# Second layer's expert routing and its shared expert: from two stages in a row to one stage with interleaved instructions

## The chip, the cores and the metric

The kernel runs on one core of a Trainium2 chip. The metric is the device time of one execution in microseconds (us). The core's engines run side by side and meet only through semaphores: TensorE (PE in the profile's rows; PEld are its weight loads), VectorE (DVE), ScalarE (ACT), GpSimd (POOL) and SyncE (SP), which here only issues DMA transfers.

## The reference, cut to what matters

The reference is a model of two layers. What matters here is the feed-forward part of the second, on 2 sequences of 2048 tokens with 256 channels (N = 4096 tokens) and 16 experts:

```python
cap = int(s * F_C / e)                                   # 2048 * 2 / 16 = 256
logits = jnp.einsum('bsd,ed->bse', hidden_states, gate_w)
scores = jax.nn.softmax(logits, axis=-1).transpose(0, 2, 1)
topk_w, topk_idx = jax.lax.top_k(scores, cap)
...
gs = jnp.einsum('bsd,fd->bsf', hidden_states, Ws_g)
us = jnp.einsum('bsd,fd->bsf', hidden_states, Ws_u)
shared = jnp.einsum('bsf,df->bsd', jax.nn.gelu(gs, approximate=False) * us, Ws_d)
return out + shared
```

Each expert picks the 256 tokens of each sequence that score highest for it. The routed experts then work on their tokens (that sum is `out`). One shared expert, with 512 hidden channels, works on all tokens. The choice of tokens and the shared expert need nothing of each other; both read the normalized tokens `hidden_states`.

## The kernel before

The program is a row of stages (`Phase`). A stage has its own tiles and semaphores, gives each engine a list of instructions that it runs in the order written, and ends in a barrier of all engines; nothing of the next stage starts before it. All order is written out by hand with `wait_ge` and `then_inc`; no scheduler moves anything. The last three stages are `topk` (`topk_routing_phase`), `shared` (`shared_phase`) and `moe1` (`moe_phase`, the routed experts). Their tiles are called `topk_...`, `shared_...` and `moe_...` in the rows.

**topk.** SP loads the tokens (`xnT`, 4 MB), the gate's weights and an identity matrix. TensorE makes the logits (L311), VectorE and ScalarE the softmax, TensorE turns the scores to 32 rows (sequence by expert) of 2048 tokens (L316), and VectorE copies them to `rows` (L344). Then VectorE runs `capacity // 8` = 32 rounds, each over the whole 32x2048 tile: the eight largest of every row (L350), their places (L351), and a copy in which these eight are replaced by -1 (L352), from which the next round starts. `link` makes an instruction raise VectorE's own semaphore and wait for it, since the next one reads its result. In the end TensorE turns the lists back (L321, L322) and SP stores them.

**shared.** SP loads `xnT` again, the shared expert's weights and `acc` (the layer's running sum, 4 MB). The 4096 tokens are 8 blocks of 512, and for each block there are four steps, 32 in all. For a step TensorE makes two products of 128 hidden channels by 512 tokens (L617; one for the gelu, one to multiply with, a "pair" below), into two of four PSUM banks. ScalarE takes the gelu of the first (L647), and VectorE multiplies it with the second into `hT` (L666, a "gated product" below). After four steps TensorE makes the block's four output products (L628), and VectorE adds each to `acc` (L657, an "add" below). TensorE's own list runs one block of pairs ahead of the output products; how far it may run ahead within the banks is set by one line, where `j` counts the products (two a step):

```python
if j >= 4:
    pe.wait_ge(hT_ready, (j - 2) // 2)
```

With `j` = 2p for pair p, the wait is for p - 1 gated products, which is the one of step p - 2. An output product further waits until the add that used its bank before it is done (`summed`). When all 32 adds are done SP stores `acc` to the output, and the stage ends when that has landed.

**moe1** loads the two lists that `topk` stored, gathers tokens by them with GpSimd, and adds into the output with GpSimd's DMA.

Of the kernel before, what the change touches and what calls it, by code (L numbers as in the profile page):

```python
# [270 lines left out]
def topk_routing_phase(nc, tag, xnT_d, wgT_d, cst, list_out, w_out, capacity):  # L271


    NTB = S // P
    R = B * E
    with Phase(nc, tag) as ph:
        xnT = ph.sb("xnT", [P, KT, N])
        wg = ph.sb("wg", [P, KT, E])
        ident = ph.sb("ident", [P, P])
        gate = ph.sb("gate", [P, NTB, B, E])  # L280
        stat = ph.sb("stat", [P, NTB, B])
        rows = ph.sb("rows", [R, S])
        top = ph.sb("top", [R, capacity])
        where = ph.sb("where", [R, capacity], U32)
        wheref = ph.sb("wheref", [R, capacity])
        listed = ph.sb("listed", [P, B, E, capacity // P], I32)
        score = ph.sb("score", [P, B, E, capacity // P])
        work = [ph.sb(f"work{i}", [R, S]) for i in range(2)]
        ps = ph.ps(banks=8)
        loaded, dve = ph.sem("loaded"), ph.sem("dve")  # L290
        logits_ready, shifted, exped = ph.sem("logits_ready"), ph.sem("shifted"), ph.sem("exped")
        gate_ready, turned, kept_ready, back = ph.sem("gate_ready"), ph.sem("turned"), ph.sem("kept_ready"), ph.sem("back")
        w_ready, stored = ph.sem("w_ready"), ph.sem("stored")
        with ph.block() as block:

            @block.sync
            def _(sp):
                for dst, src in ((xnT, halves_of(xnT_d)), (wg, halves_of(wgT_d)), (ident, cst["ident"])):
                    sp.dma_start(dst[:], src).then_inc(loaded, 16)
                sp.wait_ge(w_ready, B + 1)  # L300
                sp.dma_start(list_out, listed[:].rearrange("p b e c -> p (b e c)")).then_inc(stored, 16)
                sp.dma_start(w_out, score[:].rearrange("p b e c -> p (b e c)")).then_inc(stored, 16)
                sp.wait_ge(stored, 32)

            @block.tensor
            def _(pe):
                pe.wait_ge(loaded, 48)
                for n in range(NT):
                    b, m = divmod(n, NTB)
                    for k in range(KT):  # L310
                        mm = pe.matmul(ps[:, 0, (m * B + b) * E:(m * B + b + 1) * E], xnT[:, k, n * P:(n + 1) * P],  # L311
                                       wg[:, k, :], start=(k == 0), stop=(k == KT - 1))
                mm.then_inc(logits_ready, 1)
                pe.wait_ge(gate_ready, 1)
                for m in range(NTB):
                    mm = pe.transpose(ps[0:R, 1 + m // 4, (m % 4) * P:(m % 4 + 1) * P],  # L316
                                      gate[:, m, :, :].rearrange("p b e -> p (b e)"), ident[:, :])
                mm.then_inc(turned, 1)
                pe.wait_ge(kept_ready, 1)
                for c in range(capacity // P):  # L320
                    pe.transpose(ps[:, 6, c * R:(c + 1) * R], wheref[:, c * P:(c + 1) * P], ident[0:R, 0:R])  # L321
                    mm = pe.transpose(ps[:, 6, (2 + c) * R:(3 + c) * R], top[:, c * P:(c + 1) * P], ident[0:R, 0:R])  # L322
                mm.then_inc(back, 1)

            @block.scalar
            def _(act):
                act.wait_ge(shifted, 1)
                act.activation(gate[:], gate[:], ACT.Exp).then_inc(exped, 1)

            @block.vector  # L330
            def _(v):
                link = chain_on(v, dve)
                wide = stat[:, :, :].unsqueeze(3).broadcast_to([P, NTB, B, E])
                logits = ps[:, 0, :].rearrange("p (m b e) -> p m b e", b=B, e=E)
                v.wait_ge(logits_ready, 1)
                link(v.reduce_max(stat[:], logits, AX.X))
                v.tensor_tensor(gate[:], logits, wide, ALU.subtract).then_inc(shifted, 1)
                v.wait_ge(exped, 1)
                link(v.reduce_sum(stat[:], gate[:], AX.X))
                link(v.reciprocal(stat[:], stat[:]))  # L340
                v.tensor_tensor(gate[:], gate[:], wide, ALU.mult).then_inc(gate_ready, 1)
                v.wait_ge(turned, 1)
                turned_rows = ps[0:R, 1:5, :].rearrange("r a b -> r (a b)")
                link(v.tensor_copy(rows[:, :], turned_rows))  # L344
                src = rows

                for i in range(capacity // 8):
                    dst = work[i % 2]
                    eight = slice(8 * i, 8 * i + 8)
                    link(v.max(top[:, eight], src[:, :]))  # L350
                    v.max_index(where[:, eight], top[:, eight], src[:, :])  # L351
                    link(v.match_replace(dst[:, :], top[:, eight], src[:, :], -1.0))  # L352
                    src = dst
                v.tensor_copy(wheref[:, :], where[:, :]).then_inc(kept_ready, 1)
                v.wait_ge(back, 1)
                half = lambda i: ps[:, 6, i * 2 * R:(i + 1) * 2 * R].rearrange("p (c b e) -> p b e c", b=B, e=E)
                for b in range(B):
                    v.tensor_scalar(listed[:, b], half(0)[:, b], float(b * S), None, ALU.add).then_inc(w_ready, 1)
                v.tensor_copy(score[:], half(1)).then_inc(w_ready, 1)


# [221 lines left out]
def shared_phase(nc, tag, xnT_d, w_in_d, w_out_d, acc_d, out_d, F):  # L583

    FT = F // P
    W = 2 * F
    HT = W // P
    with Phase(nc, tag) as ph:
        xnT = ph.sb("xnT", [P, KT, N])
        acc = ph.sb("acc", [P, NT, D])  # L590
# [5 lines left out]
        loaded, stored, hid, gelu_ready, hT_ready, prod, summed = (ph.sem(n) for n in (  # L596
            "loaded", "stored", "hid", "gelu_ready", "hT_ready", "prod", "summed"))
        with ph.block() as block:

            @block.sync  # L600
            def _(sp):
                for dst, src in ((xnT, halves_of(xnT_d)), (win, halves_of(w_in_d)),
                                 (wout, w_out_d.rearrange("(k p) f -> p k f", p=P)), (acc, tiles_of(acc_d))):
                    sp.dma_start(dst[:], src).then_inc(loaded, 16)
                sp.wait_ge(summed, NT)
                sp.dma_start(tiles_of(out_d), acc[:]).then_inc(stored, 16)
                sp.wait_ge(stored, 16)

            @block.tensor
            def _(pe):  # L610
# [21 lines left out]
                pe.wait_ge(loaded, 64)  # L632
                first(0)
                for i in range(NB):
                    if i + 1 < NB:
                        first(i + 1)
                    second(i)

            @block.scalar
            def _(act):  # L640
                for i in range(NB):
                    for f in range(FT):
                        j = i * HT + 2 * f
                        act.wait_ge(hid, j + 1)
                        if j >= 4:
                            act.wait_ge(hT_ready, j // 2 - 1)
                        act.activation(gelu[:, f % 2, :], ps[:, j % 4, :], ACT.Gelu).then_inc(gelu_ready, 1)  # L647

            @block.vector
            def _(v):  # L650
                v.wait_ge(loaded, 64)

                def add_up(i):
                    for t in range(4):
                        n = 4 * i + t
                        v.wait_ge(prod, n + 1)
                        v.tensor_tensor(acc[:, n, :], ps[:, 4 + t, 0:D], acc[:, n, :], ALU.add).then_inc(summed, 1)  # L657

                for i in range(NB):
                    for f in range(FT):  # L660
                        j = i * HT + 2 * f
                        v.wait_ge(hid, j + 2)
                        v.wait_ge(gelu_ready, i * FT + f + 1)
                        if f == 0 and i >= 2:
                            v.wait_ge(prod, (i - 1) * 4)
                        v.tensor_tensor(hT[i % 2][:, f, :], gelu[:, f % 2, :], ps[:, (j + 1) % 4, :], ALU.mult).then_inc(hT_ready, 1)  # L666
                    if i:
                        add_up(i - 1)
                add_up(NB - 1)
# [1861 lines left out]
```

## Time and profile before

| | us |
|---|---|
| median of 3 runs | 5409.02 |
| lowest and highest run | 5404.99, 5413.31 |
| the profiled execution, its time | 5413.81 |
| the profiled execution, its span in the trace | 5412.0 |
| busy in that span: PE, DVE, ACT, POOL | 3800.1, 2703.5, 1847.0, 1769.3 |

The shares of busy time are averages over stages that have little to do with one another; what a change in one stage is worth is read in that stage. Times in rows are from the span's start. Durations below are those of the profiled execution, which is 4.8 us above the median.

### The profile page before, as it was taken

How to read it: one execution, taken by the hardware profiler on the slowest of the kernel's cores; microseconds unless marked ns; L12 is line 12 of the kernel's file. 1: busy time of each engine (PE TensorE's matmuls, PEld its weight loads, DVE VectorE, ACT ScalarE, POOL GpSimd, SP SyncE). 2: the span in 40 equal slices, each digit the busy share in tenths (PEclk: the TensorE clock that was granted, in tenths of full speed). 3: DMA queues.
4: the chain of work that ended last, by engine and by line, in shares of the span. 5: the costliest groups of instructions: out<-in, count | busy, mean ns of one | idle time of the engine just before them, and what ended most of it. 6: DMA issues, size and time to landing. Idle time of an engine off the chain costs nothing. (4 is left out here: it accounts for less than half of the span.)

```text
span 5412.0 us, 70023 instructions
## 1 busy us (share of the span) xinstructions
PE 3800.1 (70%) x22220; PEld 2198.4 (41%) x22220; DVE 2703.5 (50%) x3974; ACT 1847.0 (34%) x3142; POOL 1769.3 (33%) x2443
## 2 busy tenths in 40 slices
PE   3676775655287054999999999999999642048998
PEld 2236665424275023444444444444444222024554
DVE  3725611774100434666666666666666565941111
ACT  0312221111011021666666666666666400000111
POOL 0000100220201101666666666666666400000333
PEclk7867775766599577999999999999999865569999
DMA  4034358211443546766666666666666411021333
GB/s 135 31 110 108 104 131 256 69 49 48 147 155 116 172 154 224 228 215 212 210 212 208 212 208 212 208 214 214 214 210 217 152 44 63 0 74 57 104 101 81
DMA packets 551099, 795.80 MB, mean 147 GB/s; under 512 B 101937, under 2 KB 444494, under 8 KB 547163
## 3 DMA queue, kind: packets, MB, share of 16 engines
q1 hardware_dynamic: 504809, 713.70, 41.3%
q10 hardware_dynamic: 30610, 52.86, 3.8%
q0 software_dynamic: 15360, 25.00, 2.2%
q8 instruction: 197, 3.23, 0.3%
q14 instruction: 123, 1.01, 0.1%
HBM read 451.27 MB, written 339.53 MB: 146 GB/s over the span
## 5 line engine op out<-in xcount | busy, mean ns | idle before, releaser
L2122 ACT ACTIVATE att_PT<-att_ps 128x512 f32<-128x512 f32 x2048 | 1177.4, 596 | 699.6 <-PE att_ps L2065 643.9
L2065 PE MATMUL att_ps<-att_Q,att_K 105*128 105x512 bf16 (+7 forms) x2048 | 699.1, 349 | 142.1 <-ACT att_PT L2122 107.2
L2172 DVE TENSOR_REDUCE att_mh<-att_ps 128x1 f32<-128x768 f32 (+6 forms) x832 | 525.6, 657 | 392.1 <-PE att_ps L2044 384.5
L2166 DVE TENSOR_REDUCE att_mh<-att_ps 128x1 f32<-128x1024 f32 x448 | 547.6, 1222 | 269.6 <-PE att_ps L2044 268.9
L2044 PE MATMUL att_ps<-att_K,att_Q 111*128 111x512 bf16 (+7 forms) x2752 | 678.0, 330 | 1.7 <-DMA att_band<-att_sheared 1.7
L2074 PE MATMUL att_ps<-att_PT,att_V 128*32 128x512 f32 x4096 | 566.1, 626 | 0.8 <-ACT att_PT L2122 0.8
L2266 POOL TENSOR_TENSOR att_stage<-att_stage,att_one 128x256 f32<-128x256 f32 x512 | 313.4, 612 | 581.8 <-ACT att_stage L2138 562.3
L2065 PEld LDWEIGHTS att_ps<-att_Q,att_K 105*128 105x128 bf16 (+1 forms) x2048 | 202.7, 99 | 649.0 <-ACT att_PT L2122 525.4
L2237 POOL TENSOR_TENSOR att_near<-att_near,att_nm 128x384 f32<-128x384 f32 (+1 forms) x512 | 398.1, 799 | 0.0
L514 PE MATMUL moe_ps<-moe_xT,moe_win 128*128 128x256 f32 (+1 forms) x1024 | 345.5, 497 | 44.7 <-ACT moe_xT L538 44.7
L2138 ACT COPY att_stage<-att_ps 128x512 f32<-128x512 f32 x512 | 298.1, 582 | 51.0 <-PE att_ps L2019 50.9
L2060 PE MATMUL att_ps<-att_ident,att_near 128*128 128x128 f32 x1472 | 294.5, 286 | 6.9 <-ACT att_PT L2122 6.8
L456 POOL DMA_INDIRECT moe_xd<-xn,moe_lists x64 | 61.9, 968 | 725.6 <-DMA moe_score<-score 704.3
L2044 PEld LDWEIGHTS att_ps<-att_K,att_Q 105*128 105x128 bf16 (+1 forms) x2752 | 267.3, 99 | 70.4 <-issue 3.6
L2040 PE MATMUL att_ps<-att_ident,att_band 128*128 128x128 f32 x1472 | 284.4, 279 | 7.4 <-DMA att_band<-att_sheared 5.6
L2175 DVE CUSTOM_DVE_ANT_0 att_near<-att_ps,att_band 128x384 f32<-128x384 f32 (+2 forms) x576 | 281.4, 489 | 0.0
L514 PEld LDWEIGHTS moe_ps<-moe_xT,moe_win 128*128 128x128 f32 x1024 | 196.3, 194 | 182.2 <-issue 126.0
L2060 PEld LDWEIGHTS att_ps<-att_ident,att_near 128*128 128x128 f32 x1472 | 175.1, 141 | 191.6 <-ACT att_PT L2122 147.7
L523 PE MATMUL moe_ps<-moe_wout,moe_hT 128*128 128x256 f32 x1024 | 229.4, 383 | 26.1 <-DVE moe_hT L565 14.1
L2040 PEld LDWEIGHTS att_ps<-att_ident,att_band 128*128 128x128 f32 x1472 | 197.8, 144 | 67.8 <-issue 16.0
L523 PEld LDWEIGHTS moe_ps<-moe_wout,moe_hT 128*128 128x128 f32 x1024 | 192.3, 190 | 70.0 <-issue 30.3
L1534 POOL TENSOR_TENSOR mix_sq<-mix_br 128x2048 f32<-128x2048 f32 x20 | 72.0, 3599 | 405.3 <-DMA mix_br<-vtok 350.3
(331 smaller groups left out, 5556.0 us busy)
## 6 DMA issues: line engine op xcount, KB each, us to landing
att_band<-att_sheared SPq DMA_DIRECT2D x512, 384.0 KB, 4.1
att_sheared<-att_stage SPq DMA_DIRECT2D x475, 384.0 KB, 2.9
moe_win<-in_l_w SPq DMA_DIRECT2D x32, 1024.0 KB, 5.2
att_sheared<-att_stage SPq DMA_DIRECT2D x37, 512.0 KB, 3.7
moe_wout<-in_l_w SPq DMA_DIRECT2D x16, 1024.0 KB, 8.6
att_Q<-q ACTq DMA_DIRECT2D x186, 64.0 KB, 3.9
att_K<-k ACTq DMA_DIRECT2D x186, 64.0 KB, 3.7
fir_band<-in_fir_bands ACTq DMA_DIRECT2D x16, 576.0 KB, 8.5
```

The source lines that it names most:

```text
L514: mm = pe.matmul(ps[:, 2 + j % 4, i * rows:(i + 1) * rows], win[p][:, k, f * P:(f + 1) * P], xT[p][:, k, :], start=(k == 0), stop=(k == KT ...
L523: mm = pe.matmul(ps[:, 6 + t // 2, (t % 2) * D:(t % 2 + 1) * D], hT[p][:, f, t * P:(t + 1) * P], wout[p][:, f, :], start=(f == 0), stop=(f ...
L2040: pe.matmul(bank[:, (j - j0) * P:(j - j0 + 1) * P], band[:, j, 1, near_cols(j, i)], ident[:], start=(t == 0), stop=False, is_transpose=True)
L2044: mm = pe.matmul(bank[:, lo * P:hi * P], Q[b][0:rows, i * P:(i + 1) * P], K[b][0:rows, (j0 + lo) * P:(j0 + hi) * P], start=not adds, stop= ...
L2060: mm = pe.transpose(bank[:, (i - 4 * q) * P:(i - 4 * q + 1) * P], near[:, i, near_cols(i, j)], ident[:])
L2065: mm = pe.matmul(bank[:, lo * P:hi * P], K[p][0:rows, j * P:(j + 1) * P], Q[p][0:rows, (4 * q + lo) * P:(4 * q + hi) * P], start=True, sto ...
L2074: mm = pe.matmul(ps[32 * x:32 * x + 32, 6, :], V[p][:, j, :], PT[:, (4 * g + x) % PTS, :], start=(g % 4 == 0), stop=(g % 4 == 3), tile_pos ...
L2122: act.activation(PT[:, n % PTS, :], ps[:, 4 + n % 2, :], ACT.Exp, scale=SCALE).then_inc(sem["pt"], 1)
L2166: v.reduce_max(mh[:, i, at:at + 1], cols_of(lo, hi), AX.X).then_inc(sem["sc_max"], 1)
L2172: v.reduce_max(mh[:, i, at:at + 1], cols_of(x, y), AX.X)
L2237: ins = gp.tensor_tensor(near[:, i, lo:hi], near[:, i, lo:hi], nm[:, i:i + 1].broadcast_to([P, hi - lo]), ALU.add)
L2266: gp.tensor_tensor(dst, src, one[:].unsqueeze(2).broadcast_to([P, 2, P]), ALU.mult).then_inc(sem["filled"], 1)
```

## The change

The two stages become one, `topk_shared_phase`. It has both stages' tiles, loads `xnT` once, and keeps TensorE's order: logits, turn of the scores, pairs, output products. On VectorE each of the 32 rounds is followed by one gated product of the shared expert, and from the seventh round on (`LATER` = 6) by one add as well; six adds are left for the end. The last round leaves out its replacement, which nothing reads. The logits and the turned scores now use PSUM banks 4 to 7, so TensorE waits for `rows_ready` before the first output product. SP has one list of loads with two semaphores (`routing_in`, `shared_in`), and issues the store of the output ahead of the stores of the lists.

```diff
-def topk_routing_phase(nc, tag, xnT_d, wgT_d, cst, list_out, w_out, capacity):
...
-def shared_phase(nc, tag, xnT_d, w_in_d, w_out_d, acc_d, out_d, F):
...
+def topk_shared_phase(nc, tag, xnT_d, wgT_d, cst, list_out, w_out, capacity, w_in_d, w_out_d, acc_d, out_d, F):
...
+    ROUNDS, LATER = capacity // 8, 6
...
+                for dst, src in ((xnT, halves_of(xnT_d)), (wg, halves_of(wgT_d)), (ident, cst["ident"])):
+                    sp.dma_start(dst[:], src).then_inc(routing_in, 16)
+                for dst, src in ((win, halves_of(w_in_d)), (wout, w_out_d.rearrange("(k p) f -> p k f", p=P)), (acc, tiles_of(acc_d))):
+                    sp.dma_start(dst[:], src).then_inc(shared_in, 16)
                 sp.wait_ge(summed, NT)
                 sp.dma_start(tiles_of(out_d), acc[:]).then_inc(stored, 16)
-                sp.wait_ge(stored, 16)
+                sp.wait_ge(lists_ready, B + 1)
+                sp.dma_start(list_out, listed[:].rearrange("p b e c -> p (b e c)")).then_inc(stored, 16)
+                sp.dma_start(w_out, score[:].rearrange("p b e c -> p (b e c)")).then_inc(stored, 16)
+                sp.wait_ge(stored, 48)
...
+                mm.then_inc(turned, 1)
+                pe.wait_ge(shared_in, 48)
                 first(0)
+                pe.wait_ge(rows_ready, 1)
                 for i in range(NB):
                     if i + 1 < NB:
                         first(i + 1)
                     second(i)
+                pe.wait_ge(kept_ready, 1)
+                pe.wait_ge(summed, NT)
...
+                def gated(i, f):
+                    j = i * HT + 2 * f
+                    v.wait_ge(hid, j + 2)
+                    v.wait_ge(gelu_ready, i * FT + f + 1)
+                    if f == 0 and i >= 2:
+                        v.wait_ge(prod, (i - 1) * 4)
+                    v.tensor_tensor(hT[i % 2][:, f, :], gelu[:, f % 2, :], ps[:, (j + 1) % 4, :], ALU.mult).then_inc(hT_ready, 1)
+
+                def add_up(n):
+                    v.wait_ge(prod, n + 1)
+                    v.tensor_tensor(acc[:, n, :], ps[:, 4 + n % 4, 0:D], acc[:, n, :], ALU.add).then_inc(summed, 1)
...
+                v.wait_ge(rows_ready, 1)
+                v.wait_ge(shared_in, 48)
+                src = rows
+                for s in range(ROUNDS):
+                    i, f = divmod(s, ROUNDS // NB)
+                    eight = slice(8 * s, 8 * s + 8)
+                    link(v.max(top[:, eight], src[:, :]))
+                    find = v.max_index(where[:, eight], top[:, eight], src[:, :])
+                    if s + 1 < ROUNDS:
+                        link(v.match_replace(work[s % 2][:, :], top[:, eight], src[:, :], -1.0))
+                        src = work[s % 2]
+                    else:
+                        link(find)
+                    gated(i, f)
+                    if s >= LATER:
+                        add_up(s - LATER)
+                v.tensor_copy(wheref[:, :], where[:, :]).then_inc(kept_ready, 1)
+                for n in range(ROUNDS - LATER, NT):
+                    add_up(n)
...
-    topk_routing_phase(nc, "topk", xn1T, a["l1_gateT"], a, lists, score, cap1)
     flat_out = out.rearrange("b s d -> (b s) d")
-    shared_phase(nc, "shared", xn1T, a["l1_w1"][E], a["l1_w2"][E], x2, flat_out, a["l1_w2"].shape[1])
+    topk_shared_phase(nc, "topk", xn1T, a["l1_gateT"], a, lists, score, cap1, a["l1_w1"][E], a["l1_w2"][E], x2, flat_out, a["l1_w2"].shape[1])
```

The functions `first` and `second` on TensorE and ScalarE's list of gelus are those of `shared_phase`, unchanged.

How the orders stand, engine by engine (a row is line, operation, output and inputs, shape, and how many in a row). VectorE before, from the last round to the second block's adds:

```order
L350 MAX topk_top<-topk_work 32x8
L351 MAX_INDEX topk_where<-topk_top,topk_work 32x8
L352 MATCH_REPLACE topk_work<-topk_top,topk_work 32x2048
L354 CAST topk_wheref<-topk_where 32x256
...
L666 TENSOR_TENSOR shared_hT<-shared_gelu,shared_ps 128x512 x8
L657 TENSOR_TENSOR shared_acc<-shared_ps,shared_acc 128x256 x4
```

VectorE of the change: one round with its gated product, then the last two rounds and the end:

```order
L637 MAX topk_top<-topk_work 32x8
L638 MAX_INDEX topk_where<-topk_top,topk_work 32x8
L640 MATCH_REPLACE topk_work<-topk_top,topk_work 32x2048
L614 TENSOR_TENSOR topk_hT<-topk_gelu,topk_ps 128x512
L618 TENSOR_TENSOR topk_acc<-topk_ps,topk_acc 128x256
L637 MAX topk_top<-topk_work 32x8
L638 MAX_INDEX topk_where<-topk_top,topk_work 32x8
L614 TENSOR_TENSOR topk_hT<-topk_gelu,topk_ps 128x512
L618 TENSOR_TENSOR topk_acc<-topk_ps,topk_acc 128x256
L647 CAST topk_wheref<-topk_where 32x256
L618 TENSOR_TENSOR topk_acc<-topk_ps,topk_acc 128x256 x6
```

All 32 gated products and 26 of the 32 adds have moved from behind the rounds to between them. TensorE before, from the turn of the scores:

```order
L316 MATMUL topk_ps<-topk_ident,topk_gate 32x128 x16
L321 MATMUL topk_ps<-topk_ident,topk_wheref 128x32
L322 MATMUL topk_ps<-topk_ident,topk_top 128x32
...
L617 MATMUL shared_ps<-shared_xnT,shared_win 128x512 x32
L628 MATMUL shared_ps<-shared_wout,shared_hT 128x256 x16
```

and of the change:

```order
L575 MATMUL topk_ps<-topk_ident,topk_gate 32x128 x16
L551 MATMUL topk_ps<-topk_xnT,topk_win 128x512 x32
L562 MATMUL topk_ps<-topk_wout,topk_hT 128x256 x16
L551 MATMUL topk_ps<-topk_xnT,topk_win 128x512 x16
...
L562 MATMUL topk_ps<-topk_wout,topk_hT 128x256 x32
L588 MATMUL topk_ps<-topk_ident,topk_wheref 128x32
```

The shared expert's products now stand between the turn of the scores and the turn of the lists, which was directly behind the rounds.

## Rows read from the trace of the kernel before

**Rows 1.** Busy us by stretch: PE, PEld, DVE, ACT, POOL, PEclk, DMA share, GB/s.
```profile
4555.80:4778.40 222.60, 0.00 (x0) 0.00 (x0) 220.37 (x162) 0.00 (x0) 0.00 (x0) 0.50 0.00 0
4778.40:4811.40 33.00, 0.64 (x4) 0.50 (x4) 0.69 (x4) 1.28 (x1) 0.00 (x0) 0.50 0.85 304
4811.40:4980.30 168.90, 168.41 (x512) 98.49 (x512) 35.58 (x64) 19.10 (x32) 0.00 (x0) 0.98 0.00 0
```

**Rows 2.** Timeline of VectorE: first round's start, second round's start, last round's end (start, us).
```profile
4555.85 2.28 DVE L350 MAX8 topk_top<-topk_rows 32x8 f32<-32x2048 f32 x1
...
4562.80 2.28 DVE L350 MAX8 topk_top<-topk_work 32x8 f32<-32x2048 f32 x1
...
4776.08 2.26 DVE L352 MATCH_REPLACE8 topk_work<-topk_top,topk_work 32x2048 f32<-32x2048 f32 x1
4778.38 0.28 DVE L354 CAST topk_wheref<-topk_where 32x256 f32<-32x256 uint32 x1
```

**Rows 3.** Timeline: the shared stage's first product, last add, its store, the next stage.
```profile
4811.46 0.50 PEld L617 LDWEIGHTS shared_ps<-shared_xnT,shared_win 128*128 128x128 f32 x2 [32.24 <-DMA shared_acc<-x]
...
4979.91 0.42 DVE L657 TENSOR_TENSOR shared_acc<-shared_ps,shared_acc 128x256 f32<-128x256 f32 x1 [1.30 <-PE shared_ps L628]
4980.36 0.38 SPq L606 DMA_DIRECT2D out<-shared_acc  x1
4994.69 0.35 SPq L417 DMA_DIRECT2D moe_ident<-in_ident  x1
```

**Rows 4.** Groups of instructions in the shared stage: busy us, mean ns, idle before.
```profile
L617 PE MATMUL shared_ps<-shared_xnT,shared_win 128*128 128x512 f32 x256 | 114.1, 606 | 32.1 <-DMA shared_acc<-x 32.1
...
L666 DVE TENSOR_TENSOR shared_hT<-shared_gelu,shared_ps 128x512 f32<-128x512 f32 x32 | 22.0, 688 | 125.1 <-PE shared_ps L617 125.1
L647 ACT ACTIVATE shared_gelu<-shared_ps 128x512 f32<-128x512 f32 x32 | 19.1, 597 | 162.0 <-PE shared_ps L617 162.0
L657 DVE TENSOR_TENSOR shared_acc<-shared_ps,shared_acc 128x256 f32<-128x256 f32 x32 | 13.6, 425 | 39.8 <-PE shared_ps L628 39.8
```

**Rows 5.** Timeline of TensorE's weight loads: spacing of the pairs' products.
```profile
4812.47 0.34 PEld L617 LDWEIGHTS shared_ps<-shared_xnT,shared_win 128*128 128x128 f32 x1 [0.52 <-issue]
4813.32 0.34 PEld L617 LDWEIGHTS shared_ps<-shared_xnT,shared_win 128*128 128x128 f32 x1 [0.52 <-issue]
...
4818.02 0.19 PEld L617 LDWEIGHTS shared_ps<-shared_xnT,shared_win 128*128 128x128 f32 x1 [0.24 <-issue]
4818.45 0.19 PEld L617 LDWEIGHTS shared_ps<-shared_xnT,shared_win 128*128 128x128 f32 x1 [0.24 <-issue]
```

**Rows 6.** Timeline: one block's output products on TensorE.
```profile
4842.05 7.07 PE L628 MATMUL shared_ps<-shared_wout,shared_hT 128*128 128x256 f32 x32
```

**Rows 7.** Busy us by stretch, as in rows 1: idle and busy TensorE.
```profile
454.00:459.40 5.40, 0.04 (x2) 0.07 (x2) 4.99 (x16) 0.50 (x1) 0.00 (x0) 0.62 0.04 9
459.40:463.00 3.60, 2.19 (x17) 1.93 (x18) 2.47 (x3) 0.00 (x0) 0.00 (x0) 0.50 0.62 181
...
1493.60:1630.00 136.40, 118.28 (x544) 100.17 (x544) 5.53 (x8) 23.20 (x39) 0.00 (x0) 1.00 0.45 153
4811.40:4817.60 6.20, 6.14 (x8) 2.53 (x9) 0.00 (x0) 0.60 (x1) 0.00 (x0) 0.50 0.00 0
4817.60:4980.00 162.40, 162.27 (x506) 95.96 (x504) 35.28 (x64) 18.51 (x31) 0.00 (x0) 1.00 0.00 0
```

**Rows 8.** The chain of waits: a VectorE wait that is already met.
```profile
5075.12 0.04 DVEq L564
5075.16 0.04 issue
```

**Rows 9.** DMA issues of the two stages: KB each, median us to landing.
```profile
topk_xnT<-xn1T SPq DMA_DIRECT2D x1, 4096.0 KB, 12.0
...
shared_xnT<-xn1T SPq DMA_DIRECT2D x1, 4096.0 KB, 12.8
...
shared_acc<-x SPq DMA_DIRECT2D x1, 4096.0 KB, 27.4
```

More of the change, by code:

```diff
@@ L268, in _ @@
                 v.tensor_scalar(slot[:], place[:], float(E * capacity), None, ALU.add).then_inc(w_ready, 1)
-def topk_routing_phase(nc, tag, xnT_d, wgT_d, cst, list_out, w_out, capacity):
[L274 to L359, printed above, removed]
@@ L580, in _ @@
                     v.tensor_tensor(X[:], X[:], gate[:].unsqueeze(2).broadcast_to([P, NT, D]), ALU.mult).then_inc(weighted, 1)
-def shared_phase(nc, tag, xnT_d, w_in_d, w_out_d, acc_d, out_d, F):
+def topk_shared_phase(nc, tag, xnT_d, wgT_d, cst, list_out, w_out, capacity, w_in_d, w_out_d, acc_d, out_d, F):
+    NTB = S // P
+    R = B * E
     FT = F // P
@@ L587, in shared_phase @@
     HT = W // P
+    ROUNDS, LATER = capacity // 8, 6
     with Phase(nc, tag) as ph:
         xnT = ph.sb("xnT", [P, KT, N])
+        wg = ph.sb("wg", [P, KT, E])
+        ident = ph.sb("ident", [P, P])
+        gate = ph.sb("gate", [P, NTB, B, E])
+        stat = ph.sb("stat", [P, NTB, B])
+        rows = ph.sb("rows", [R, S])
+        top = ph.sb("top", [R, capacity])
+        where = ph.sb("where", [R, capacity], U32)
+        wheref = ph.sb("wheref", [R, capacity])
+        listed = ph.sb("listed", [P, B, E, capacity // P], I32)
+        score = ph.sb("score", [P, B, E, capacity // P])
+        work = [ph.sb(f"work{i}", [R, S]) for i in range(2)]
         acc = ph.sb("acc", [P, NT, D])
@@ L595, in shared_phase @@
         ps = ph.ps()
-        loaded, stored, hid, gelu_ready, hT_ready, prod, summed = (ph.sem(n) for n in (
-            "loaded", "stored", "hid", "gelu_ready", "hT_ready", "prod", "summed"))
+        (routing_in, shared_in, dve, logits_ready, shifted, exped, gate_ready, turned, rows_ready, kept_ready, back, lists_ready, stored,
+         hid, gelu_ready, hT_ready, prod, summed) = (ph.sem(n) for n in (
+            "routing_in", "shared_in", "dve", "logits_ready", "shifted", "exped", "gate_ready", "turned", "rows_ready", "kept_ready", "back",
+            "lists_ready", "stored", "hid", "gelu_ready", "hT_ready", "prod", "summed"))
         with ph.block() as block:
@@ L630, in second @@
                         mm.then_inc(prod, 1)
-                pe.wait_ge(loaded, 64)
+                pe.wait_ge(routing_in, 48)
+                for n in range(NT):
+                    b, m = divmod(n, NTB)
+                    for k in range(KT):
+                        mm = pe.matmul(ps[:, 4, (m * B + b) * E:(m * B + b + 1) * E], xnT[:, k, n * P:(n + 1) * P],
+                                       wg[:, k, :], start=(k == 0), stop=(k == KT - 1))
+                mm.then_inc(logits_ready, 1)
+                pe.wait_ge(gate_ready, 1)
+                for m in range(NTB):
+                    mm = pe.transpose(ps[0:R, 4 + m // 4, (m % 4) * P:(m % 4 + 1) * P],
+                                      gate[:, m, :, :].rearrange("p b e -> p (b e)"), ident[:, :])
+                mm.then_inc(turned, 1)
+                pe.wait_ge(shared_in, 48)
                 first(0)
+                pe.wait_ge(rows_ready, 1)
                 for i in range(NB):
@@ L637, in _ @@
                     second(i)
+                pe.wait_ge(kept_ready, 1)
+                pe.wait_ge(summed, NT)
+                for c in range(capacity // P):
+                    pe.transpose(ps[:, 4, c * R:(c + 1) * R], wheref[:, c * P:(c + 1) * P], ident[0:R, 0:R])
+                    mm = pe.transpose(ps[:, 4, (2 + c) * R:(3 + c) * R], top[:, c * P:(c + 1) * P], ident[0:R, 0:R])
+                mm.then_inc(back, 1)
             @block.scalar
             def _(act):
+                act.wait_ge(shifted, 1)
+                act.activation(gate[:], gate[:], ACT.Exp).then_inc(exped, 1)
                 for i in range(NB):
@@ L650, in _ @@
             def _(v):
[L651 to L668, printed above, removed]
@@ L669, in _ @@
-                add_up(NB - 1)
+                link = chain_on(v, dve)
+                def gated(i, f):
[8 more added lines that the diff above has]
+                    v.tensor_tensor(acc[:, n, :], ps[:, 4 + n % 4, 0:D], acc[:, n, :], ALU.add).then_inc(summed, 1)
@@ new lines, in _ @@
+                wide = stat[:, :, :].unsqueeze(3).broadcast_to([P, NTB, B, E])
+                logits = ps[:, 4, :].rearrange("p (m b e) -> p m b e", b=B, e=E)
+                v.wait_ge(logits_ready, 1)
+                link(v.reduce_max(stat[:], logits, AX.X))
+                v.tensor_tensor(gate[:], logits, wide, ALU.subtract).then_inc(shifted, 1)
+                v.wait_ge(exped, 1)
+                link(v.reduce_sum(stat[:], gate[:], AX.X))
+                link(v.reciprocal(stat[:], stat[:]))
@@ new lines, in _ @@
+                v.tensor_tensor(gate[:], gate[:], wide, ALU.mult).then_inc(gate_ready, 1)
+                v.wait_ge(turned, 1)
+                v.tensor_copy(rows[:, :], ps[0:R, 4:8, :].rearrange("r a b -> r (a b)")).then_inc(rows_ready, 1)
+                v.wait_ge(rows_ready, 1)
[14 more added lines that the diff above has]
+                        add_up(s - LATER)
@@ new lines, in _ @@
+                v.tensor_copy(wheref[:, :], where[:, :]).then_inc(kept_ready, 1)
+                for n in range(ROUNDS - LATER, NT):
+                    add_up(n)
+                v.wait_ge(back, 1)
+                half = lambda i: ps[:, 4, i * 2 * R:(i + 1) * 2 * R].rearrange("p (c b e) -> p b e c", b=B, e=E)
+                for b in range(B):
+                    v.tensor_scalar(listed[:, b], half(0)[:, b], float(b * S), None, ALU.add).then_inc(lists_ready, 1)
+                v.tensor_copy(score[:], half(1)).then_inc(lists_ready, 1)
```

3 lines of the change are left out of this document (removed).

## The prediction

> **What bounds the kernel now.** The stages are parted by barriers, so I read each by itself. First the busy time by stretch [rows 1]. In the rounds (222.6 us) VectorE is busy for 220.37 us and TensorE for nothing. In the shared stage (168.9 us) TensorE is busy for 168.41 us and VectorE for 35.58 us. Between them lie 33.0 us in which no engine works to speak of: barrier, and loads at 304 GB/s. So one stage is VectorE's, one is TensorE's, and neither engine does more than wait in the other's. The timeline gives the ends: first round at 4555.85 [rows 2], last add from 4979.91 to 4980.33, `acc` stored from 4980.36, next stage from 4994.69 [rows 3]. The stretch that the change rewrites is 4980.33 - 4555.85 = **424.5 us**. Before it and behind it the same work stays.
>
> **What VectorE has to do in the new stage.** The engine runs its list in order, so its time is a sum, if nothing that it waits for is late.
> - Rounds: (4778.38 - 4555.85) / 32 = 6.954 us each with their own gaps [rows 2], 222.5 us for 32. The last replacement goes: 4778.38 - 4776.08 = 2.3 us. Left: 220.2 us.
> - 32 gated products at 0.688 us [rows 4]. Each has waits of its own for TensorE and ScalarE. A wait of VectorE that is already met shows as 0.04 us, and as much again before the next instruction [rows 8]. I add 0.08 us: 0.77 us, 24.6 us in all. Bounds: no added wait (22.0 us), and 0.08 us for each of three waits (29.7 us).
> - 25 adds between the rounds before the last gated product, 0.425 us [rows 4] and 0.04 us for the wait: 11.5 us (10.6 to 12.6).
> - Together 220.2 + 24.6 + 11.5 = 256.3 us to the end of the last gated product.
> - Tail: the last block's four output products wait for that gated product. They take 7.07 us at the full clock [rows 6], 14.1 us at half. TensorE has stood idle for some us by then, so I take 8.5 us. The last add and its wait are 0.5 us. The 26th add, the cast of the list and the first of the last six adds lie under these products; the turn of the lists is behind them and lies under the store of `acc`, 14.3 us with its barrier [rows 3].
>
> Sum: 256.3 + 8.5 + 0.5 = **265.3 us** against 424.5 us, **159.2 us less**. All of the shared stage's products, the 33.0 us between the stages and the second load of `xnT` go under VectorE's list.
>
> **What is late by design.** The new loads of weights and `acc` stand behind the routing loads in SP's queue. Today `xnT` lands 12.0 us after its issue in the routing stage, and 12.8 us in the shared stage, where 5.5 MB stand behind it and `acc`, at the end, lands after 27.4 us [rows 9]. So transfers land about in order of issue, and the start slips by the difference, 0.8 us; the bound above is that all land together, 27.4 - 12.0 = 15.4 us. The shared loads need some 28 us from the start of the stage, while the first round starts some 50 us after it, so VectorE's and TensorE's waits for them cost nothing. The stores of the two lists now stand behind that of `acc` in SP's queue: 64 KB at the 304 GB/s of the load stretch [rows 1] are 0.2 us, and I take 0.5 us. Net saving: 159.2 - 0.8 - 0.5 = **157.9 us**.
>
> **Is TensorE on time?** This is the step on which the sum hangs. A pair is 8 of the profile's products (256 over 32 steps [rows 4]). Their spacing is 0.43 us at the full clock, 0.85 us at half [rows 5]: 3.43 or 6.84 us a pair. A block is four pairs and its output products: 4 x 3.43 + 7.07 = 20.8 us at 2.4 GHz, 4 x 6.84 + 14.14 = 41.5 us at 1.2. VectorE's four rounds with four gated products and four adds are 4 x (6.954 + 0.77 + 0.46) = 32.7 us. So the clock decides.
>
> By the line `(j - 2) // 2` pair p may start when gated product p - 2 is done, more than a round (8.2 us) and another round's three scans before it is needed. Three rounds of four hold one pair alone: 6.84 us at half clock and 0.6 us of gelu [rows 4] fit. The tight place is the fourth: pair, then output products, and the first add of that block comes 8.2 us after TensorE may begin. At the full clock it is ready after 3.43 + 1.77 = 5.2 us; at half after 6.84 + 3.53 = 10.4 us, 2.2 us late. The rows give something between. Idle TensorE (0.04 us busy in 5.4) is followed by a clock at half [rows 7]. With products back to back it was at half for 6.2 us, then at 1.00 to the end of the stage; and in a stretch of 136 us where it was busy for 118, it stayed at 1.00 [rows 7]. After a pair at full clock TensorE idles for 8.2 - 3.4 = 4.8 us, so I expect most pairs to start at half and the burst of pair and output products to rise within itself: 6.2 us at half is 6.2 / 6.84 of the pair, the rest takes 0.3 us, the first output product 1.77 us: 8.3 us, against 8.2. I book 0 for it, with 2.2 us for each of seven blocks (15 us) as the bound.
>
> A rule of the Trainium skill speaks against this change. TensorE: Matmul & The Clock Gate, section on HAM oscillation, tells of a matmul kernel whose short bursts, parted by waits, each began at the throttled clock again, so that every burst paid. The drop in the rows above agrees. Taken for every product of the stage, it is the second rival below, some 66 us more than my sum.
>
> **Rivals.**
> 1. *Late in every block*: the burst stays at half through the first output product. 7 x 2.2 us and a tail of 14.1 us: 15 + 6 = 21 us, about 5272 us. For it: the drop of the clock in idle stretches [rows 7]. Against: TensorE's rise after 6.2 us.
> 2. *TensorE at half clock throughout becomes the bound*: 8 x 41.5 = 332 us in place of 265, 5317 us. For it: every pause. Against: at half clock TensorE would have no pauses left (41.5 against 32.7 us a block), and products without pauses are just what ran at 1.00 from 4817.6 on [rows 7]. It contradicts itself.
> 3. *Slower than before*: the lookahead does not hold, and a pair starts only when the gated product of the step right before is done. VectorE then waits in every round, which decides from 159 / 32 = 5.0 us a round on. A pair held back until the round's scans are done and run at half costs 6.84 + 0.6 = 7.4 us a round, 238 us, so 5251 + 238 = 5489 us. Against it: the wait line and four banks allow two pairs ahead, and in the shared stage VectorE waited for TensorE since TensorE was the slower one [rows 4], not since it was held back.
> 4. *No change*: the rounds' scans run slower beside TensorE and ScalarE by as much as is saved, 158 / 32 = 4.9 us a round, and the time stays at 5409 us. Nothing in the rows shows VectorE slowed by them: its gated product kept 0.688 us with both busy [rows 4].
>
> **How the numbers follow.** The profiled execution took 5413.8 us, so after the change 5413.8 - 157.9 = 5255.9; on the median of the runs, 4.8 us lower, 5409.0 - 157.9 = **5251 us**, which I predict. Chances: my sum within its small bounds 0.74 (5242 to 5262), rival 1 0.18 (5262 to 5280), rival 2 0.05, rival 3 0.02, rival 4 0.01. Below: no added waits is 3.5 us less, a tail at full clock 1.4 us, run to run 4 us (lowest against median): 5242. Above: three waits a product 6 us, rival 1's 21 us: 5278. With rivals 2 to 4 outside, 5242 to 5278 holds most; I allow for a late start that I have not seen. A change of under 0.2% (11 us) is about what a measurement of this kernel can't tell from none. Faster 0.97, same 0.01, slower 0.02.
>
> **What would show it.** Right: one stage in place of two; VectorE busy for over 95% from the first round to the last gated product, some 256 us; rounds 7.7 us apart at first and 8.2 us from the seventh; TensorE at 60 to 75% with a granted clock between 0.5 and 1; the scans at 2.26 to 2.28 us as before; 14 us from last add to the next stage; that stage as long as before. Wrong: VectorE's idle time before adds or gated products put down to TensorE (rivals 1 to 3, by its size and TensorE's clock); scans over 2.3 us (rival 4); a first round more than 1 us later after the stage's start (loads that share the queue).

## The result, and the profile after

The changed kernel took 5240.9 us, median of four runs (5219.9 to 5254.6), beside 5407.0 for the kernel before; the ratio is 0.9688, with a 95% interval of 0.9662 to 0.9715. Timed again later it was 5234.7 beside 5412.1, 0.9679 (0.9654 to 0.9704). I had forecast 5251 in a range of 5242 to 5278. The sign was right and so, within 5%, was the size of the saving (157.9 us forecast, 166.1 between the medians), but both medians lie under the range, by 1.1 and 7.3 us. Single runs of one kernel differ by more than that (35 us here), so by how much the range was missed is in part chance. The trace shows the error more plainly than the totals do, since the stage's own length hardly scatters: from its first load to the next stage's first transfer the two stages took 489.5 us, and the one takes 322.5 us, 167.0 us less, where I had 157.9.

The first view is the busy time by stretch, from the first round to the last gated product and from there to the last add (columns as in [rows 1]):

```profile
4530.10:4777.80 247.70, 185.71 (x476) 96.45 (x474) 245.51 (x216) 18.78 (x32) 0.00 (x0) 0.90 0.00 0
4777.80:4786.90 9.10, 8.57 (x32) 7.01 (x32) 2.90 (x9) 0.00 (x0) 0.00 (x0) 0.84 0.00 0
```

VectorE is busy for 245.51 of 247.70 us, and TensorE for 185.71 of them; in [rows 1] each had a stretch of its own. The granted clock is 0.90 on average. The groups of instructions in the stage (mean ns, idle time before):

```profile
L637 DVE MAX8 topk_top<-topk_work 32x8 f32<-32x2048 f32 x31 | 70.4, 2273 | 0.0
...
L614 DVE TENSOR_TENSOR topk_hT<-topk_gelu,topk_ps 128x512 f32<-128x512 f32 x32 | 22.0, 688 | 1.1
...
L618 DVE TENSOR_TENSOR topk_acc<-topk_ps,topk_acc 128x256 f32<-128x256 f32 x32 | 13.3, 417 | 6.2 <-PE topk_ps L562 6.2
```

The search kept its 2.27 us and the gated product its 0.688 us, as in [rows 2, 4]. From the first round on, VectorE waits for TensorE's products only in front of the last four adds. In the list of waits this is the first row (us in total, number of times, longest us):

```profile
DVE topk_acc L618 <- PE topk_ps L562: 6.2, 4, 2.3
```

The timeline of VectorE shows where my sum was off: first a round without an add, then a place with one.

```profile
4542.31 2.26 DVE L640 MATCH_REPLACE8 topk_work<-topk_top,topk_work 32x2048 f32<-32x2048 f32 x1
4544.60 0.69 DVE L614 TENSOR_TENSOR topk_hT<-topk_gelu,topk_ps 128x512 f32<-128x512 f32 x1
4545.21 2.28 DVE L637 MAX8 topk_top<-topk_work 32x8 f32<-32x2048 f32 x1
...
4582.35 0.69 DVE L614 TENSOR_TENSOR topk_hT<-topk_gelu,topk_ps 128x512 f32<-128x512 f32 x1
4582.96 0.42 DVE L618 TENSOR_TENSOR topk_acc<-topk_ps,topk_acc 128x256 f32<-128x256 f32 x1
4583.29 2.27 DVE L637 MAX8 topk_top<-topk_work 32x8 f32<-32x2048 f32 x1
```

The gated product starts at 4544.60 and lasts 0.69 us, yet the next search starts 0.61 us after it, before its end; the add of 0.42 us holds the engine for 0.33. I had booked 0.77 and 0.46. The waits in front of the gated product, which were already met, added nothing: it starts 2.29 us after the replacement ahead of it (4542.31), and in the kernel before the next search did the same (4560.51 to 4562.80). At the end of the stage:

```profile
4786.50 0.43 DVE L618 TENSOR_TENSOR topk_acc<-topk_ps,topk_acc 128x256 f32<-128x256 f32 x1 [1.30 <-PE topk_ps L562]
4786.95 0.38 SPq L537 DMA_DIRECT2D out<-topk_acc  x1
...
4787.96 7.46 SPq L539 DMA_DIRECT2D lists<-topk_listed  x1
4795.46 1.26 SPq L540 DMA_DIRECT2D score<-topk_score  x1
4801.73 0.33 SPq L326 DMA_DIRECT2D moe_ident<-in_ident  x1
```

The last gated product ended at 4777.84, so the last output products and adds took 9.1 us; the store and the barrier took 14.8 us, 0.44 us more than in [rows 3].

TensorE's clock, by stretches around one block (columns as in [rows 1]):

```profile
4594.70:4598.80 4.10, 0.01 (x1) 0.00 (x0) 4.07 (x5) 0.00 (x0) 0.00 (x0) 1.00 0.00 0
4598.80:4604.30 5.50, 5.40 (x8) 2.03 (x8) 5.47 (x7) 0.60 (x1) 0.00 (x0) 0.69 0.00 0
4604.30:4606.70 2.40, 0.00 (x0) 0.00 (x0) 2.37 (x3) 0.00 (x0) 0.00 (x0) 0.99 0.00 0
4606.70:4612.00 5.30, 5.26 (x9) 2.35 (x10) 5.26 (x6) 0.60 (x1) 0.00 (x0) 0.68 0.00 0
4612.00:4625.00 13.00, 12.92 (x47) 8.58 (x46) 12.87 (x11) 1.07 (x2) 0.00 (x0) 1.00 0.00 1
```

The first pair shown begins at 1.00 and falls to half clock while it runs; the second is at half from its start and rises within itself (0.69 and 0.68 on average, 5.4 and 5.3 us). The output products and the pair behind them run at 1.00. Two stretches within the first pair show its fall:

```profile
4598.86:4599.60 0.74, 0.74 (x2) 0.48 (x3) 0.74 (x2) 0.00 (x0) 0.00 (x0) 1.00 0.00 0
4599.80:4603.20 3.40, 3.40 (x5) 1.31 (x4) 3.37 (x3) 0.60 (x1) 0.00 (x0) 0.51 0.00 0
```

Other pairs take 3.7 us, at the full clock (1.00), as the one before the next block's output products in the timeline of TensorE:

```profile
4606.74 5.34 PE L551 MATMUL topk_ps<-topk_xnT,topk_win 128*128 128x512 f32 x8 [2.49 <-DVE topk_hT L614]
...
4638.27 3.70 PE L551 MATMUL topk_ps<-topk_xnT,topk_win 128*128 128x512 f32 x8 [2.49 <-DVE topk_hT L614]
```

Of the 21 pairs of the stage that have idle time of TensorE ahead of them, 9 took 3.7 us and 12 took 5.3 to 6.8 us. Of the seven pairs that stand right before a block's output products between the rounds, four took 3.7 us and three 5.3 to 5.4. The first add of none of these blocks waited.

### The profile page after: what moved, and what is told of

It reads as the page before. It is cut to its first block and busy times, and to the rows that moved or that the text cites. A ratio compares the mean times of both kernels' runs of the same rounds, so it can differ in the third digit from the quotient of the medians.

```text
span 5218.0 us, 70004 instructions
## 1 busy us (share of the span) xinstructions
PE 3805.6 (73%) x22220; PEld 2197.8 (42%) x22220; DVE 2695.7 (52%) x3972; ACT 1847.3 (35%) x3142; POOL 1770.7 (34%) x2443
## 5 line engine op out<-in xcount | busy, mean ns | idle before, releaser
L2057 PE MATMUL att_ps<-att_PT,att_V 128*32 128x512 f32 x4096 | 555.0, 614 | 0.8 <-ACT att_PT L2105 0.8
```

What stands on the lines that cost most here:

```text
L2057: mm = pe.matmul(ps[32 * x:32 * x + 32, 6, :], V[p][:, j, :], PT[:, (4 * g + x) % PTS, :], start=(g % 4 == 0), stop=(g % 4 == 3), tile_pos ...
```

## The experiments

The yardstick is the stretch from the first round to the last add (424.5 us before, 256.8 in the changed kernel's first trace, 255.4 in its second) or to the last gated product (247.74 and 247.76), since the totals of single runs scatter by more than the differences at issue. My theory was that the inserted instructions cost less than their busy time, as one that waits for no result of VectorE starts under the end of the one ahead. The rival was that the miss lies in other stages or in scatter.

**Wait for each inserted instruction's own end.**

```diff
                     v.tensor_tensor(hT[i % 2][:, f, :], ..., ALU.mult).then_inc(hT_ready, 1)
+                    v.wait_ge(hT_ready, i * FT + f + 1)
...
                     v.tensor_tensor(acc[:, n, :], ..., ALU.add).then_inc(summed, 1)
+                    v.wait_ge(summed, n + 1)
```

> Each gated product and each add is followed by a wait for its own completion; nothing else changes. Measured by the stretch from the first round to the last add (256.8 us in the changed kernel, 424.5 before). Theory 1 (the 8.6 us that I missed lie in my price of the inserted instructions: one that waits for no result of VectorE starts before the one ahead of it is recorded as ended, so it costs 0.60 and 0.33 us and not 0.77 and 0.46): the next instruction now starts 0.04 us behind the end, gated 0.73, add 0.46 us, 32 x 0.125 + 25 x 0.13 = 7.3 us more, 264 us, and the rounds 8.14 us apart in place of 7.88. Rival (what I missed lies in other stages or in the scatter of the runs, and waits that are met at once are free): 256.8 us, within 1 us.

Measured: 254.8 us to the last gated product, 7.0 us more; 262.5 to the last add, 5.7 us more than in the first trace of the changed kernel and 7.1 more than in the second (the part behind the last gated product took 7.8 us here, for 9.1 and 7.7). The timeline of VectorE:

```profile
4600.75 0.69 DVE L614 TENSOR_TENSOR topk_hT<-topk_gelu,topk_ps 128x512 f32<-128x512 f32 x1
4601.47 0.42 DVE L619 TENSOR_TENSOR topk_acc<-topk_ps,topk_acc 128x256 f32<-128x256 f32 x1
4601.93 2.28 DVE L639 MAX8 topk_top<-topk_work 32x8 f32<-32x2048 f32 x1
```

The steps are now 0.72 and 0.46 us. A wait that is met as soon as the engine is through costs 0.11 to 0.13 us here, in lost overlap more than in idle time. With such waits the stretch comes within 1.5 us of the 256.3 that I had priced.

**The same instructions where VectorE waits for itself anyway.** `later` raises VectorE's semaphore, `settle` waits for it.

```diff
-                    link(v.max(top[:, eight], src[:, :]))
+                    later(v.max(top[:, eight], src[:, :]))
+                    gated(i, f)
+                    settle()
...
-                        link(v.match_replace(work[s % 2][:, :], top[:, eight], src[:, :], -1.0))
+                        later(v.match_replace(work[s % 2][:, :], top[:, eight], src[:, :], -1.0))
...
-                    gated(i, f)
                     if s >= LATER:
                         add_up(s - LATER)
+                    settle()
```

> The gated product moves between a round's search for the eight largest and the search for their places, the add between the replacement and the next round, so that both stand where VectorE waits for its own result. Same work, same count of instructions. Theory 1: each of these two gaps in a round (0.04 us of idle time and 0.09 us of lost overlap) closes, 32 x 0.13 + 26 x 0.13 = 7.5 us less, 249.3 us from the first round to the last add. Rival (a wait that is met at once costs nothing, so its place is indifferent): 256.8 us, within 1 us.

Measured: 247.0 us to the last add, 9.8 less than in the first trace and 8.4 less than in the second, where 7.5 was expected; to the last gated product 238.5, 9.2 less. The timeline of VectorE over one round's end:

```profile
4641.49 2.26 DVE L651 MATCH_REPLACE8 topk_work<-topk_top,topk_work 32x2048 f32<-32x2048 f32 x1
4643.68 0.40 DVE L618 TENSOR_TENSOR topk_acc<-topk_ps,topk_acc 128x256 f32<-128x256 f32 x1
4644.01 2.27 DVE L646 MAX8 topk_top<-topk_work 32x8 f32<-32x2048 f32 x1
4646.21 0.66 DVE L614 TENSOR_TENSOR topk_hT<-topk_gelu,topk_ps 128x512 f32<-128x512 f32 x1
```

The add now starts under the end of the replacement (4643.68 against 4641.49 + 2.26 = 4643.75), the gated product under that of the search. Same work, same count, 7.64 us a round for 7.88. Up to the start of the last round that is 6.7 us; the other 2.5 us are the last round, whose gated product now stands ahead of the search for the places. Both runs went the theory's way by 7 to 9 us, on a stretch that agrees to 0.02 us between two traces of the changed kernel; the rival, which had no change beyond 1 us, is out.

**TensorE one pair less ahead.**

```diff
-                            pe.wait_ge(hT_ready, (j - 2) // 2)
+                            pe.wait_ge(hT_ready, j // 2)
```

> TensorE's pairs wait for one gated product more (j // 2 in place of (j - 2) // 2), so a pair may start only when the gated product of the step right before is done. Theory (the pairs' lookahead is what keeps TensorE on time, and only the block's first add is close): a pair alone still fits under the scans of a round (3.4 to 6.8 against 7.0 us), but each block's pair and first output product now start one round later than the first add wants them: 5.2 us at the full clock to 8.6 us late, seven times, 36 to 60 us more, 293 to 317 us from the first round to the last add. Rival 3 of the prediction by its own price (7.4 us in every round): 495 us. A lookahead that is not needed at all: 257 us.

Measured: 300.9 us, 44 more, inside the 293 to 317 expected. The first row of VectorE's waits, and one of them in the timeline:

```profile
DVE topk_acc L618 <- PE topk_ps L562: 49.6, 11, 8.6
```

```profile
4624.91 0.43 DVE L618 TENSOR_TENSOR topk_acc<-topk_ps,topk_acc 128x256 f32<-128x256 f32 x1 [5.52 <-PE topk_ps L562]
```

All of the loss stands in front of adds, none in front of a gated product: the last four adds wait 4.8 us, and the first adds of seven blocks the other 44.8. So the lookahead matters, at the place that I had called tight; and rival 3's price (7.4 us a round) was wrong, since a pair held back to the round's start still fits under its scans.

**One stage without the interleaving**: rounds first, then all gated products and adds.

```diff
                         link(find)
-                    gated(i, f)
-                    if s >= LATER:
-                        add_up(s - LATER)
...
+                for i in range(NB):
+                    for f in range(FT):
+                        gated(i, f)
+                    for n in range(4 * i - 4, 4 * i):
+                        if n >= 0:
+                            add_up(n)
...
```

> One stage with one set of loads as in the changed kernel, but VectorE runs all its rounds first and all gated products and adds behind them. Theory (the gain is two things, the boundary with its loads, and the overlap of the engines): rounds 220.2 us, then TensorE's 168.4 us of products less the two pairs that it made ahead (3.4 to 6.8 us each), some 158 us and the last add: 379 us from the first round to the last add, so 45 of the 168 us come from the one stage alone and 123 from the interleaving. Rival (most of the gain is the interleaving's in form only, the boundary and the second load being the main cost): under 330 us.

Measured: 383.0 us, where 379 was expected. Its two stretches (columns as in [rows 1]):

```profile
4543.30:4763.50 220.20, 4.92 (x12) 1.90 (x10) 218.00 (x159) 1.00 (x2) 0.00 (x0) 0.52 0.00 0
4763.50:4926.40 162.90, 161.35 (x496) 95.24 (x496) 35.76 (x66) 17.91 (x30) 0.00 (x0) 0.98 0.00 0
```

So 41.5 us of the 167.7 saved in this stretch come from having one stage (the 33.0 us of [rows 1], the last replacement, products made ahead), and 126 us from the interleaving.

**Twice TensorE's pairs.**

```diff
-                        for k in range(KT):
+                        for k in list(range(KT)) * 2:
```

> TensorE makes every pair of the shared expert's products twice into the same banks (the second time overwrites the first with the same values), so its load of pairs doubles; VectorE's list is unchanged. At the full clock a block then takes 8 x 3.43 + 7.07 = 34.5 us on TensorE against 31.5 us (4 x 7.88) on VectorE. Theory (TensorE without pauses runs at the full clock, so that the half clock can't make it the bound): it becomes the bound by some 3 us in each of seven blocks, 278 us from the first round to the last add, with a granted clock of 0.95 or more. Rival 2 of the prediction (TensorE stays at half clock in this stage): 8 x (8 x 6.84 + 14.14) = 551 us.

Measured: 274.4 us, where 278 was expected, with TensorE busy throughout and its clock at 1.00:

```profile
4564.80:4831.50 266.70, 266.12 (x732) 138.82 (x730) 246.19 (x216) 19.10 (x32) 0.00 (x0) 1.00 0.00 0
```

VectorE now waited for 11 adds, 23.1 us in all. TensorE became the bound, and without pauses it ran at 2.4 GHz. Rival 2 contradicts itself as argued.

**Stores by block.**

```diff
-                sp.wait_ge(summed, NT)
-                sp.dma_start(tiles_of(out_d), acc[:]).then_inc(stored, 16)
+                for i in range(NB):
+                    sp.wait_ge(summed, 4 * i + 4)
+                    sp.dma_start(tiles_of(out_d)[:, 4 * i:4 * i + 4, :], acc[:, 4 * i:4 * i + 4, :]).then_inc(stored, 16)
...
```

> SP stores the output in eight pieces, each as soon as its block's four adds are done; the lists are stored behind them. Nothing else changes. Expected: only the last piece (512 KB, 1.5 us at the 347 GB/s of the whole store) and the lists lie behind the last add, so that from the last add to the next stage's first transfer 14.8 us become 4 to 6 us, and the stretch from the first round to the last add stays at 256.8 us, within 1 us. Rival (the stores beside the rounds slow VectorE's or TensorE's work, or the lists' stores wait for their own chain anyway): less than half of the 10 us is gained.

Measured: 4.2 us from the last add to the next stage in place of 14.8, and 247.7 us to the last gated product, unchanged. To the last add it was 255.4 us, as in the second trace of the changed kernel. The stores beside the rounds cost nothing that shows.

**The changed kernel again, and all of it together.** The second kernel has the edits of two experiments above (waits filled, stores by block). Besides, one more gated product stands in its 27th round and one more add in each of the last four, and the tokens are loaded in four pieces:

```diff
+                for q in range(4):
+                    at = slice(q * N // 4, (q + 1) * N // 4)
+                    sp.dma_start(xnT[:, :, at], halves_of(xnT_d)[:, :, at]).then_inc(part_in[q], 16)
...
+                    if n % (NT // 4) == 0:
+                        pe.wait_ge(part_in[n // (NT // 4)], 16)
...
+                    if s in (0, 26):
+                        gated(*divmod(g, FT))
+                        g += 1
+                    for _ in range((s >= LATER) + (s >= 28)):
```

> The changed kernel once more, timed beside the next one. By its trace the stage takes 322.6 us where the two took 489.5; the other stages run the same instructions and scattered by more than the miss (the attention stage alone took 2163 to 2197 us in the traces so far). Expected: the stage within 1 us of 322.6, and a ratio to the kernel before of 0.966 to 0.972 (167 us in 5407 is 0.969).

> Together: the inserted instructions where VectorE waits for its own result (9.8 us less as measured), stores by block (9 to 10 us), one gated product and four adds moved ahead so that the last block's output products lie under the last rounds (a tail of 9.1 us in the changed kernel, of some 4 us less), and the tokens loaded in four pieces so that the logits start with the first one (12 us of load become some 4, 8 us less, unless the logits then wait for the later pieces; they take 27.5 us in all, the load 12). Expected: the stage 322.6 - 31 = 292 us, 5210 us beside 5241 for the changed kernel, faster than both. Rival (the pieces don't add up, since the stage's end hangs on the lists and not on the adds): the stage over 300 us.

Measured: the changed kernel's stage took 320.9 us in this trace, 1.65 less than in the first; 1.4 us of the difference lie behind the last gated product (7.7 us for 9.1, at a granted clock of 1.00 for 0.84), 0.3 us ahead of the first round. The combined kernel took 5212.8 us (5208.9 to 5217.8), ratio 0.9638 (0.9622 to 0.9655), and its stage 292.2 us, as expected (292). It is faster than both: its slowest run lies under the fastest of the changed kernel's eight (5219.9). VectorE's waits for the shared expert's products come down to one in it:

```profile
DVE topk_hT L621 <- PE topk_ps L556: 0.5, 1, 0.5
```

**How far the untouched stages scatter.** No edit: the kernel before, traced twice more.

> The kernel before, unchanged, for a second trace of the stages that the change does not touch. In nine traces of the changed kernel and its variants all other stages together took 4894 to 4935 us, the attention stage alone 2163 to 2197; the one trace of the kernel before has 4922.5 and 2186. Theory (this scatter is of the program and the chip, and the change has no part in it): 4894 to 4935 us again, the two merged stages 489.5 us within 2. Rival (the change shortens the stages ahead of it as well, by some 10 us): 4920 us or more in every trace of the kernel before.

> The kernel before once more, as the run ahead of it: a third trace of the untouched stages. Theory: 4894 to 4935 us in the other stages. Rival: 4920 us or more.

Measured: 4896.1 and 4909.6 us in the other stages, and 489.1 and 489.4 in the two. In the changed kernel and its variants the others took 4893.9 to 4934.5 us. So the scatter is there without the change; where in the earlier stages it arises was not tried.

## Why the prediction came out as it did

- *The rounds* (220.2 us): right. The search is unchanged at 2.27 us beside busy TensorE and ScalarE, which rules out rival 4.
- *The inserted instructions*: **the step that failed is the price "I add 0.08 us: 0.77 us" with its bounds, and the 0.46 us of the add.** I took the busy time as the floor and added waits to it. Measured, a gated product holds the engine for 0.60 us and an add for 0.33, both less than their busy time. Only the last gated product counts with its whole 0.69 us, so the sum was too long by 31 x 0.17 + 0.08 + 25 x 0.13 = 8.6 us: to the last gated product I had 256.3 us, and it was 247.7. These are 8.6 of the 9.1 us by which the stage saved more than my 157.9; the start makes up the rest. The first two experiments show the cause: with a wait behind each inserted instruction the steps were 0.72 and 0.46 us. Because the lower bound rested on "no added wait", the range was closed where it should have been open.
- That was to be seen in the trace of before: the two scans of each round that don't wait for each other overlap in its timeline of VectorE (4558.25 + 2.27 = 4560.52, and the next begins at 4560.45), while behind `link` there is a gap, as between [rows 2]'s rows.

```profile
4558.25 2.27 DVE L351 FIND_INDEX8 topk_where<-topk_top,topk_rows 32x8 uint32<-32x2048 f32 x1
4560.45 0.06 DVE L352 MATCH_VALUE_LOAD topk_work<-topk_top,topk_rows 32x8 f32 x1
```

  The Trainium skill has it too: VectorE: DVE Perf Modes, section Two Vector instructions with no wait between them, models that an instruction with no wait ahead of it is held back to the end of its forerunners if its operands start in another group of 32 partitions than the last ones did. Here all start at the first partition, and the trace agrees: nothing is held (0.61 us from start to start for 0.69 of busy time). The same page of the Trainium skill, section The DRAIN you can't avoid, reports eight copies that took the same time with and without a semaphore after each. Here the 56 such waits ahead of the last gated product's end cost 7.0 us, so in this kernel the measurement decides against that.
- *The tail* (8.5 us and the last add 0.5): right, 9.1 us, and 7.7 in the other trace.
- *The start* (0.8 us later): 0.25 us (50.91 for 50.66 us from the first load to the first round), and nothing in the second trace (50.62). *The lists behind the store* (0.5 us): 0.44.
- *TensorE on time*: the outcome was right (no add or gated product between the rounds waited, and rival 1 did not come about), the course of the clock was not the one that I gave. I had most pairs start at half clock, and the pair before the output products run 6.2 us at half and 0.3 us at full, with the first output product 8.3 us in all. Measured, that pair took 3.7 us in four blocks and 5.3 to 5.4 in three, so with 1.77 us for the first output product some 5.5 to 7.2 us, and VectorE gave 7.88. At my 6.5 us for the pair the first add would by this sum have been some 0.4 us late in the shorter rounds, so that booking 0 held by a margin that I had not derived. The rule of the Trainium skill (TensorE: Matmul & The Clock Gate, section on HAM oscillation), that each burst behind a wait begins throttled and pays for it, agrees with the trace in part: 12 of the 21 pairs behind idle time ran in part at half clock, one of those shown began at full clock, and 9 ran in 3.7 us. What the clock costs here changes next to nothing in the stage's time, because VectorE is the bound; only the tail, 9.1 us for 7.7, shows it.
- Of the signs named beforehand, VectorE's share (99%), TensorE's (75%), the clock, the 14 us at the end and the unchanged next stage came as said; the rounds are 7.55 and 7.88 us apart and not 7.7 and 8.2, and the last gated product ends after 247.7 us and not some 256, which is the failed step again.

## What to carry to other kernels

Where two stages are bound by two different engines and need nothing of each other, the time to expect of the merged one is the bound engine's list, and the order within it is worth a look of its own. Price an instruction that is put between others by the start-to-start distance of two neighbours in the trace with no wait between them, not by its busy time, and put it where the engine waits for its own result anyway. Then ask of the other engine only whether its tightest place is still on time, and how much lookahead keeps it so.

## What the runs showed of the hardware

The issue of a transfer can keep SP for several us while earlier ones are under way. In the changed kernel SP issues `acc` behind five loads of 5.6 MB together:

```profile
4482.91 6.48 SPq L535 DMA_DIRECT2D topk_acc<-x  x1
```

That issue took 6.48 us. The bytes alone do not explain it: in the kernel before, `acc` stood behind three loads of 5.5 MB together, and its issue took 0.89 us. Which difference makes it, the two small loads ahead or another, was not tried. The first list's issue took 7.46 us behind the 4 MB store (shown with the end of the stage). In the kernel before, where that store comes later, it took 0.34 us, and 0.34 us again with the stores by block. Behind the slow issue of `acc` nothing was due, and behind that of the first list stood only the second list's store. The part from the last add to the next stage came out 0.44 us longer than in [rows 3], so they can have cost little.
